# Row copies in step order, fewer groups gathered ahead and unclamped keys in a four-layer graph kernel

### Which function is being tuned?

```python
# first layer: weighted mean of the neighbours, then a dense product
m = h[src] * w
agg = segment_sum(m, dst); cnt = segment_sum(ones, dst)
x = layernorm(x + relu(concat([h, agg / max(cnt, 1)]) @ W.T + b))
...
# last layer, for each of two heads; row = src, col = dst
h = inputs * Wh
score = (h @ ah[:D])[row] + (h @ ah[D:])[col]
e = exp(where(score > 0, score, 0.2 * score))
h_prime = segment_sum(e[:, None] * inputs[col], row) / segment_sum(e, row)[:, None]
x = layernorm(x + mean over heads of h_prime)
```

### What does the change do?

In the last pass ScalarE copies each group's rows out of the ring into a buffer in the order of steps (as the attention pass did already); the messages, the scores and the release of the ring go by that buffer, and the ring has 16 groups where it had 20. Inside the two plans nine and seven groups are gathered, the remaining ones at the start of the pass. The keys are no longer clamped to -1 outside of the window. In the first pass the clearing of the sums, the setup of edge scores and the weight products come after the first groups' one-hots, and a group's eight window numbers are loaded together.

```diff
     def go_on(self, pool, table, s_used, done):
...
+        for g in range(done, self.groups):
+            self.gather(pool, table, g, g)
...
-            ring.fill(pool, table)
+            ring.fill(pool, table, early)
...
-                lk(dve.tensor_scalar(rel[0:n], pd[0:n, b, 0:P], base[0:n, g:g + 1], None, ALU.subtract))
-                lk(dve.tensor_scalar(lo[0:n], rel[0:n], 0.0, None, ALU.is_ge))
-                lk(dve.scalar_tensor_tensor(out=lo[0:n], in0=rel[0:n], scalar=float(P), in1=lo[0:n], op0=ALU.is_lt, op1=ALU.mult))
-                lk(dve.scalar_tensor_tensor(out=lo[0:n], in0=rel[0:n], scalar=1.0, in1=lo[0:n], op0=ALU.add, op1=ALU.mult))
-                lk(dve.tensor_scalar(key[0:n, b], lo[0:n], -1.0, None, ALU.add))
+                lk(dve.tensor_scalar(key[0:n, b], pd[0:n, b, 0:P], base[0:n, g:g + 1], None, ALU.subtract))
...
 # first_pass, VectorE
             def add(n, r):
+                _, js = nc.values_load_multi_w_load_instructions(m.winrow[0:1, bass.ds(n * U, U)], [mybir.EngineType.DVE],
+                                                                 min_val=0, max_val=WINS - 1)
                 dve.wait_ge(s_mm, n + 1)
-                for s in range(U):
-                    add_to_window(dve, m, ps[:, r % 2, s, 0:WD], n * U + s, WD, s_acc)
+                for s, j in enumerate(js):
...
                 onehots(dve, m, oh[:, r % 2], key_st[:, r], s_oh)
+                if first and r == 0:
+                    dve.memset(m.acc[:], 0.0).then_inc(s_ones, 1)
+                    dve.wait_ge(s_ones, 2)
                 if after(first, 1, r):
                     add(n - 1, (r - 1) % RINGS)
+                if first and r == RINGS - 1:
+                    set_up()
...
 # pass_3
-            ring.go_on(pool, m.x3_d, s_msg)
+            ring.go_on(pool, m.x3_d, s_rows, m.early3)
...
             def weigh(n, r):
-                slots = slots_of(nc, m, mybir.EngineType.Activation, ring, n)
...
-                for s, slot in enumerate(slots):
+                for s in range(U):
                     for h in range(HEADS3):
-                        ins = act.activation(msg[:, r % 2, s, h * D:(h + 1) * D],
-                                             ring.rows[:, bass.ds(slot, 1), 0:D].rearrange("p o d -> p (o d)"), ACT.Copy,
+                        ins = act.activation(msg[:, r % 2, s, h * D:(h + 1) * D], rows[:, r, s, 0:D], ACT.Copy,
                                              scale=msg[:, r % 2, s, HEADS3 * D + h:HEADS3 * D + h + 1])
                 ins.then_inc(s_msg, 1)
+
+            def take_rows(n, r):
+                slots = slots_of(nc, m, mybir.EngineType.Activation, ring, n)
+                ring.wait_for(act, m, n)
+                if since(n, RINGS):
+                    act.wait_ge(s_msg, n - RINGS + 1)
+                for s, slot in enumerate(slots):
+                    ins = act.copy(rows[:, r, s, :], ring.rows[:, bass.ds(slot, 1), :].rearrange("p o w -> p (o w)"))
+                ins.then_inc(s_rows, 1)
 
             def body(n, place):
                 r = place % RINGS
                 if not (isinstance(n, int) and n + 2 >= GROUPS):
                     stage(n + 2, (r + 2) % RINGS)
+                take_rows(n, r)
+                ring.stage(act, idx, n, place)
                 if since(n, 1):
                     weigh(*ago(n, r, 1))
-                    ring.stage(act, idx, n - 1, (place - 1) % ring.groups)
...
             def score(n, r):
                 lc.turn(0, n, SC)
-                slots = slots_of(nc, m, mybir.EngineType.DVE, ring, n)
                 dve.wait_ge(s_recv, n + 1)
...
-                ring.wait_for(dve, m, n)
-                for s, slot in enumerate(slots):
-                    ins = dve.tensor_tensor(part[:, s, :], recv[:, s, :],
-                                            ring.rows[:, bass.ds(slot, 1), D:RW].rearrange("p o w -> p (o w)"), ALU.add)
-                lc(ins)
+                dve.wait_ge(s_rows, n + 1)
+                lc(dve.tensor_tensor(part[:], recv[:], rows[:, r, :, D:RW], ALU.add))
...
+        m.early, m.early3 = 9, 7
...
-                    ring = Ring(nc, m, "ring3", RW, 20, held)
-                    step_plan(nc, m, m.by_src_d[0:EDGES], (m.to_dst_d[0:EDGES],), ring, m.x3_d, False)
+                    ring = Ring(nc, m, "ring3", RW, 16, held)
+                    step_plan(nc, m, m.by_src_d[0:EDGES], (m.to_dst_d[0:EDGES],), ring, m.x3_d, m.early3, False)
```

More of the change, by code:

```diff
@@ L251, in close, with fill, go_on @@
         pool.wait_ge(self.s_spare, 16)
-    def fill(self, pool, table):
+    def fill(self, pool, table, groups):
         pool.wait_ge(self.s_first, 1)
-        for g in range(self.groups):
+        for g in range(groups):
             self.gather(pool, table, g, g)
-    def go_on(self, pool, table, s_used):
+    def go_on(self, pool, table, s_used, done):
         def body(g, q):
@@ L287, in slots_of, with step_plan @@
     return nc.values_load_multi_w_load_instructions(m.slotrow[0:1, bass.ds(n * U, U)], [engine], min_val=0, max_val=ring.slots - 1)[1]
-def step_plan(nc, m, to, arrays, ring, table, pens, own=None):
+def step_plan(nc, m, to, arrays, ring, table, early, pens, own=None):
     with ExitStack() as ctx:
@@ L311, in step_plan @@
         num = [r[:].bitcast(F32) if r.dtype != F32 else r[:] for r in raw]
-        sel, rel, lo, key = sb("sel", [P, 2, 2, P]), sb("rel", [P, P]), sb("lo", [P, P]), sb("key", [P, 2, P])
+        sel, rel, key = sb("sel", [P, 2, 2, P]), sb("rel", [P, P]), sb("key", [P, 2, P])
         keyb, pen = sb("keyb", [P, 2, P], BF16), sb("pen", [P, 2, P + 1])
@@ L325, in step_plan @@
         WINF = TURN + 2 + 10 + (1 if pens else 0)
-        PER = 7 if pens else 5
+        PER = 3 if pens else 1
         OUTS = 32 if pens else 16
@@ L608, in rows_in @@
     return (n - r) * (u * 16 // RINGS) + u * 16
[L611 to L617, removed]
 def load_nodes(eng, x_sb, x, sem):
@@ L814, in _ @@
         def _(pool):
-            ring.go_on(pool, table, s_msg)
+            ring.go_on(pool, table, s_msg, m.early)
         @block.tensor
@@ L830, in scores @@
                 if among(i, 1):
+                    if isinstance(i, int) and i == 1:
+                        pe.wait_ge(s_dve, 10)
                     pe.wait_ge(s_eaT, i)
@@ L842, in scores, with weights @@
                     ins.then_inc(s_turned, 1)
[L844 to L850, removed]
+                if isinstance(i, int) and i == 0:
+                    weights()
+            def weights():
+                pe.wait_ge(s_dve, 7)
+                pe.transpose(pw[:, 0:D], w_sb[:], m.ident[0:D, 0:D])
+                pe.matmul(pw[:, D:D + 2 * HEADS], w_sb[:], a3[:, 0:2, :].rearrange("p t h -> p (t h)"), start=True, stop=True)
+                pe.matmul(pw[:, 256:256 + HEADS], we8[:].rearrange("p e i -> p (e i)"), a3[:, 2, :],
+                          start=True, stop=True).then_inc(s_pw, 1)
+            pe.wait_ge(s_ones, 1)
             passes(pe, group, scores)
@@ L855, in add @@
             def add(n, r):
+                _, js = nc.values_load_multi_w_load_instructions(m.winrow[0:1, bass.ds(n * U, U)], [mybir.EngineType.DVE],
+                                                                 min_val=0, max_val=WINS - 1)
                 dve.wait_ge(s_mm, n + 1)
-                for s in range(U):
-                    add_to_window(dve, m, ps[:, r % 2, s, 0:WD], n * U + s, WD, s_acc)
+                for s, j in enumerate(js):
+                    there = m.acc[:, bass.ds(j, 1), 0:WD].rearrange("p o w -> p (o w)")
+                    if since(n, 1) or s > 0:
+                        dve.wait_ge(s_acc, n * U + s)
+                    dve.tensor_tensor(there, there, ps[:, r % 2, s, 0:WD], ALU.add).then_inc(s_acc, 1)
             def body(n, r, first, last):
@@ L864, in body @@
                 onehots(dve, m, oh[:, r % 2], key_st[:, r], s_oh)
+                if first and r == 0:
+                    dve.memset(m.acc[:], 0.0).then_inc(s_ones, 1)
+                    dve.wait_ge(s_ones, 2)
                 if after(first, 1, r):
                     add(n - 1, (r - 1) % RINGS)
-            link = Link(dve, s_dve)
-            dve.memset(m.acc[:], 0.0).then_inc(s_ones, 1)
-            dve.memset(msg[:, :, :, D:D + 1], 1.0).then_inc(s_ones, 1)
-            link(dve.tensor_scalar(start[:], m.row[:, 0:E8], float(EDIM), None, ALU.mult))
@@ new lines, in set_up @@
+            def set_up():
+                link = Link(dve, s_dve)
+                link(dve.tensor_scalar(start[:], m.row[:, 0:E8], float(EDIM), None, ALU.mult))
+                link(dve.tensor_scalar(off[:], start[:], m.col[:, 0:1], None, ALU.subtract))
+                link(dve.tensor_scalar(inside[:], off[:], 0.0, None, ALU.is_le))
+                link(dve.tensor_scalar(off[:], off[:], -float(EDIM), None, ALU.is_gt))
+                link(dve.tensor_tensor(inside[:], inside[:], off[:], ALU.mult))
+                dve.wait_ge(s_w, 16 * (3 + HEADS))
```

(24 more changed lines are left out.)

### Where does the old version spend its time?

The page is one execution under the profiler, slowest core; times in us unless marked ns, Lnnn a source line. Parts: engine busy times, 40 slices in busy tenths (PEclk is TensorE's granted clock), DMA queues, the critical chain, the costliest instruction groups (busy, mean ns, idle before and its releaser), DMA issues. The chain is left out here.

```text
span 18179.3 us, 308276 instructions
## 1 busy us (share of the span) xinstructions
PE 7968.8 (44%) x37359; PEld 7212.8 (40%) x37360; DVE 9528.7 (52%) x29380; ACT 5143.7 (28%) x21700; POOL 12047.1 (66%) x12648
## 2 busy tenths in 40 slices
PE   5445433345566666654333333334233333333333
PEld 4444433335555555552333333333233333333332
DVE  4333333336777777776777763334344444444444
ACT  2222222224444444433211110000233333333332
POOL 5777777766777777764777777774455555555551
PEclk6555555555555555556555555555555555555555
DMA  3111111114333333334111111112112222222221
GB/s 79 43 43 44 36 27 27 27 32 107 86 87 87 86 88 89 88 93 146 26 26 26 30 44 27 27 27 34 33 42 42 43 42 42 42 43 42 42 42 27
DMA packets 714912, 936.82 MB, mean 52 GB/s; under 512 B 296631, under 2 KB 326921, under 8 KB 711331
## 3 DMA queue, kind: packets, MB, share of 16 engines
q0 software_dynamic: 405680, 430.78, 14.3%
q1 hardware_dynamic: 307831, 494.19, 8.8%
HBM read 711.99 MB, written 205.77 MB: 50 GB/s over the span
## 5 line engine op out<-in xcount | busy, mean ns | idle before, releaser
L242 POOL DMA_INDIRECT ring_rows<-t_d,ring_tiles x6256 | 5971.2, 954 | 2060.3 <-issue 1721.7
L242 POOL DMA_INDIRECT ring_rows<-x_d,ring_tiles x3128 | 2972.1, 950 | 2235.4 <-ACT ring_tiles L279 1338.0
L242 POOL DMA_INDIRECT ring_rows<-in_x,ring_tiles x3128 | 2969.5, 949 | 1069.9 <-issue 886.0
L1045 PE MATMUL l_ps<-ring_rows,l_oh 128*128 x6464 | 1482.9, 424 | 2542.1 <-DMA ring_rows<-t_d,ring_tiles 1298.3
L1045 PEld LDWEIGHTS l_ps<-ring_rows,l_oh 128*128 128x128 f32 x6464 | 1409.0, 330 | 2616.7 <-issue 2616.7
L825 PE MATMUL l_ps<-l_msg,l_oh 128*128 128x65 f32 x6464 | 1480.7, 421 | 2125.8 <-DVE acc L617 1045.1
L825 PEld LDWEIGHTS l_ps<-l_msg,l_oh 128*128 128x128 f32 x6464 | 1409.2, 330 | 2205.8 <-DVE acc L617 1857.3
L617 DVE TENSOR_TENSOR acc<-acc,l_ps 128x65 f32 x3232 | 723.8, 224 | 2419.0 <-DVE acc L617 1776.9
L1572 PE MATMUL gat_ps<-gat_msg,gat_oh 128*128 128x72 f32 x6464 | 1488.4, 425 | 1107.6 <-DVE gat_msg L1632 1107.6
L2097 PE MATMUL p_pr<-srb,p_ohT 128*128 x3232 | 436.7, 185 | 3379.4 <-DVE p_sc L2146 3231.3
L1572 PEld LDWEIGHTS gat_ps<-gat_msg,gat_oh 128*128 128x128 f32 x6464 | 1409.0, 330 | 1224.1 <-DVE gat_tot L1652 1155.9
(11 more groups left out here) (350 smaller groups left out, 11614.9 us busy)
## 6 DMA issues: line engine op xcount, KB each, us to landing
cur_d<-gat_cur SPq DMA_DIRECT2D x404, 288.0 KB
gat_keyrow<-keyb_d SPq DMA_DIRECT2D x404, 256.0 KB
p_keyrow<-keyb_d SPq DMA_DIRECT2D x404, 256.0 KB, 3.3
ring_rows<-t_d,ring_tiles POOLq DMA_INDIRECT x6256, 2.4
t_d<-mi_tab SPq DMA_DIRECT2D x49, 1024.0 KB, 4.3
ring_rows<-in_x,ring_tiles POOLq DMA_INDIRECT x3128
ring_rows<-x_d,ring_tiles POOLq DMA_INDIRECT x3128, 2.5
l_ea<-in_edge_attr SPq DMA_DIRECT2D x50, 500.0 KB
```

The source lines that it names most:

```text
L242: pool.indirect_dma_start(self.rows[:, q * U + s, :], None, table, bass.IndirectOffsetOnAxis(self.idx[:, q, s:s + 1], 0), engine_sem=signa ...
L1045: ins = pe.matmul(ps[:, r % 2, s, 0:D], oh[:, r % 2, s, :], row, start=True, stop=True)
```

### How long did it take before?

| what | before |
|---|---|
| time, median of 2 runs (lowest to highest) | 18197.53 us (18178.63 to 18216.43) |
| profiled execution: its own time, span of its profile | 18181.14 us, 18179.3 us |
| GpSimd busy | 12047.1 us, 66% of the span |
| VectorE busy | 9528.7 us, 52% |
| TensorE matmuls busy | 7968.8 us, 44% |
| ScalarE busy | 5143.7 us, 28% |
| GpSimd busy from 13.7 to 4100 us (first pass and the end of its plan) | 2982.38 us of 4086.30 |
| GpSimd busy from 12660 to 18130 us (last plan and last pass) | 2965.23 us of 5470.00 |
| VectorE busy from 12660 to 18130 us | 2296.31 us |

### What was expected?

VectorE was taken to bound the last pass at 12.98 us per step group, falling to 10.15 with three engines close together. 18,197.5 - 1,145 (last pass) - 134 - 55 (ends) = 16,860 us, range 16,690 to 17,150.

### Faster or slower?

The edit saved 8.4% of the run time.

The changed kernel takes 16660.6 us, median of 2 runs (16657.47 to 16663.72), against 18197.53 us: a ratio of 0.9158, 95% interval 0.9131 to 0.9185. The forecast was 16,860 us, 16,690 to 17,150.

A forecast was written before the change was run, and what follows sets the result against it.

The forecast's parts named there:

- VectorE set the pace: Last pass before the change: VectorE, working or loading registers, paces at 12.98 us per step group while the other engines wait.
- VectorE falls to 9.6 us: Last pass: moved loads and merged additions take 1.2 + 1.25 + 0.95 us off VectorE's 12.98, leaving about 9.6 per step group.
- GpSimd at 9.7 us per step group: Last pass: eight gathers of 949 ns plus 0.3 us of issue each make 9.7 us per step group.
- ScalarE at 9 to 10 us: Last pass: activations 3.93 us, copies 1.29 after up to 3.73 of loads and waits, small instructions 0.8: 9.0 to 10.
- Three engines close together, so 10.15 us: Last pass: VectorE, GpSimd and ScalarE limits lie close, so an estimated 10.15 us per step group, gaining 1,145 us over 404.
- The ends, 134 and 55 us: VectorE's 134 us wait before the last pass goes; about half of GpSimd's 101.7 us first-pass stand goes, 55 us.
- The shorter key chain and the moved setup: First pass: claimed to add almost nothing, since the rest of that pass is bound by gathers.
- The other side: Last pass: ScalarE's slot loads line up with copies, activations and VectorE's window additions; loop stays at 13 us, about 18,000 in all.

### Why the time came out below the range

**The cause.** In the last pass VectorE's instruction stream, mainly its register loads, set the pace at 12.93 us per step group. With the loads for the scores gone from it, VectorE needs 8.48 us in the first groups, and 8.75 us over the pass once a fourth of the gathers is left out; so the gathers on GpSimd set the pace, at 9.60 us over the pass. That is 1,344 of the 1,517 us between the profiled executions. Putting the loads of ring slots and of the needed group's number and the eight small additions back on VectorE, and nothing else, cost 1,105 us; the last pass alone as changed, with the plans, keys and first pass as before, gained 1,371 us.

**VectorE set the pace: right.** The prediction said so from its idle time ahead of the reduction and the additions. The profile put 724 us in 3,000 of GpSimd's idle down to ScalarE's staging, which looks like a late release of the ring. With the ring given back as late as before, the changed kernel lost only 40 us; with the loads and additions back on VectorE, GpSimd waited for the staging 618 us in 3,000 although the ring was given back early.

**VectorE falls to 9.6 us: too high.** The prediction took 3.4 us off 12.98; the engine came down by 4.2 us to 8.75. With VectorE's loads of slots and needed group alone put back a group took 11.13 us, so they are worth 11.13 - 8.75 = 2.38 us, close to the 1.2 + 1.25 that the prediction took off. The largest missed term is the turn of VectorE's loop of four groups. From 14500 to 17500 us of the kernel before, VectorE stood 168.0 us at it in 58 turns, 2.9 us each, or 0.7 us per group; in the changed kernel 22.8 us in 75. The line of the kernel before:

```profile
DVE p_ohT L2126 <- issue: 168.0, 58, 3.1
```

**GpSimd at 9.7 us per step group: right.** Gathers of 945 ns and 0.3 us of issue ran back to back, 9.70 us per group. With six gathers of eight the kernel took 16346 us, 314 us less than the changed kernel, and VectorE set the pace again.

**ScalarE at 9 to 10 us: wrong.** It needs some 6 us, 5.82 and the staging. The prediction counted up to 3.73 us of loads and waits ahead of the copies, from a row of the attention pass; that idle was ended by a DMA, so it was in part or whole a wait for gathered rows. In the first groups of the changed pass, where rows lay ready, the loads left 0.38 us of idle behind the 16 activations.

**Three engines close together, so 10.15 us: the step that failed.** The prediction expected VectorE, GpSimd and ScalarE at 9.6, 9.7 and 9 to 10 us, and put the pace at 10.15 us, an estimate above all three, for friction between equals. There was one limit at 9.7 us, with 8.75 and 6 us behind it, and the pass as a whole ran at 9.60 us, since it began with rows gathered ahead. (10.15 - 9.60) x 404 = 222 us is the miss: the same sum with 9.60 us gives 16,638 us. That GpSimd's limit was the longest is why the wrong sizes of the other two did harm only through this allowance.

**The ends, 134 and 55 us: near in size.** VectorE began 131.6 us sooner behind the last plan's first gather; that gather came 41.9 us sooner, 36.7 of them by the end of the first pass. What the early counts are worth in a pass that is bound by gathers is another number, which the prediction did not work out; that its terms came near is in part luck. With whole rings gathered in the plans and the last pass as changed, GpSimd stood 113 us at the last pass's start, and the kernel lost 102 us there and 41 us ahead of the last plan. The shorter key chain and the moved setup are in these numbers; they were not tried by themselves.

**The other side,** ScalarE's loads in line with everything else at 13 us, did not come: in the changed pass ScalarE waited 1223.2 of 2,900 us for gathered rows.

### What carries over to other kernels?

When an engine is 40% busy and everything waits for it, count the idle times put down to issue between its own instructions; loads of registers for addresses are work. Here they cost VectorE 2.4 us per group and left ScalarE, which had 16 activations to run, 0.38 us of idle. Look at the first instruction of a loop's turn too. Before charging a gap as a cost, read what ended it. With limits of 9.7, 8.75 and 6 us this pass took the longest of them; add friction only if a trace shows it.

### What did the runs show of the hardware?

The turn of VectorE's loop cost 2.9 to 3.0 us in the kernel before and in the one with loads and additions put back, and 0.3 us in the changed one and with either put back alone. The instruction queue's packets go the same way. Waits of the changed kernel, 13500 to 16400 us, and its row of the instruction queue:

```profile
DVE p_ohT L2139 <- issue: 22.8, 75, 0.3
```

```profile
q14 instruction: 911, 7.46, 0.1%
```

With loads and additions put back the queue's row is this:

```profile
q14 instruction: 1387, 11.36, 0.2%
```

That is 476 packets more for some 100 turns of the loop. The profile counts 296324 instructions in the changed kernel, 305164 with the loads alone (22 more per group) and 307992 with loads and additions (29 more): the dear turn came between these two. This suggests that code is loaded again at each turn once the loop is past some length; that the packets are VectorE's code, and the length, were not tested. The Trainium skill, page "Runtime: NRT & Kernel Launch", section "Instruction fetch mechanics", says that an engine holds two pages of instructions and that a taken branch to a target outside of them waits for a fetch; the 2.9 us against 0.3 us agree with such a wait, while the size of a page is shown by no run here.

A gather's time on GpSimd was 945 ns in the changed kernel and 955 ns when VectorE made eight small additions per group in place of one; with 950 ns in the kernel with the last pass alone as changed and 947 ns with loads and eight additions put back, the cause is open.
